# One addition for four blocks' sums, one short tile per super, and split first-layer products in a two-layer CIN tower

**Profile.** One profiled execution on the slowest core, in us unless ns is written; L12 is line 12 of the kernel. 1 busy time (PEld: TensorE's weight loads), 2 busy tenths in 40 slices (PEclk: granted clock), 3 DMA queues, 4 the chain that ended last, 5 costly groups with the idle time before them and its releaser, 6 DMA issues.

```text
span 882.3 us, 14394 instructions
## 1 busy us (share of the span) xinstructions
PE 850.2 (96%) x3550; PEld 662.3 (75%) x3550; DVE 803.3 (91%) x2648; ACT 681.3 (77%) x2277; POOL 714.3 (81%) x646
## 2 busy tenths in 40 slices
PE   2698999999999999999999999999999999999997
PEld 2376777777777777777777777777777777777775
DVE  3389999999999999999999999999999999999965
ACT  3476788887878888778888877888888787888861
POOL 6387888888888888889888888888888888777751
PEclk8899999999999999999999999999999999999999
DMA  5890624408071441808044170805317080530000
GB/s 185 182 177 3 154 11 94 71 18 148 3 157 8 95 69 29 136 4 158 7 107 58 39 125 4 161 4 118 46 40 124 4 161 3 128 33 1 1 0 1
DMA packets 87830, 63.30 MB, mean 72 GB/s; under 512 B 72385, under 2 KB 78657, under 8 KB 85826
## 3 DMA queue, kind: packets, MB, share of 16 engines
q1 hardware_dynamic: 81410, 56.74, 34.7%
q0 software_dynamic: 4096, 2.11, 1.5%
q10 hardware_dynamic: 2240, 3.54, 1.2%
HBM read 59.00 MB, written 3.36 MB: 71 GB/s over the span
## 4 chain that ended last, share of the span: by engine, by line
PE 93%; DVE 2%; DMA 2%; SPq 1%; POOL 1%; issue 1%; ACT 0%; DVEq 0%
PE P L788 27%; PE P L792 26%; PE P L791 26%; PE acc L773 6%; PE acc L782 2%; PE acc L781 2%; PE acc L783 2%; DVE acc L669 1%; PE acc L768 1%; POOL gathered L392 1%; DMA R<-x_dram 1%; SPq L334 1%; PE acc L841 1%; PE x_ps L841 0%; DMA x_dram<-x 0%
## 5 line engine op out<-in xcount | busy, mean ns | idle before, releaser
L500 ACT ACTIVATE t<-P,xT 128x128 f32<-128x128 f32 x2048 | 582.3, 375 | 116.6 <-PE P L792 109.8
L402 POOL TENSOR_TENSOR t<-t 128x512 f32<-128x512 f32 x384 | 497.1, 1295 | 116.6 <-ACT t L500 103.8
L669 DVE SCALAR_TENSOR_TENSOR acc<-P,xT,acc 128x128 f32<-128x128 f32 x1664 | 471.9, 342 | 36.1 <-PE P L792 35.6
L788 PE MATMUL P<-w_hi,u_hi 128*128 128x512 f32 x1024 | 434.1, 424 | 9.2 <-ACT t L500 3.8
L792 PE MATMUL P<-w_hi,u_lo 128*128 128x512 f32 x1024 | 401.4, 392 | 0.0
L791 PE MATMUL P<-w_lo,u_hi 128*128 128x512 f32 x1024 | 400.5, 391 | 0.0
L788 PEld LDWEIGHTS P<-w_hi,u_hi 128*128 128x128 f32 x1024 | 192.8, 188 | 77.2 <-DVE s_parts L689 16.0
L791 PEld LDWEIGHTS P<-w_lo,u_hi 128*128 128x128 f32 x1024 | 192.9, 188 | 51.4 <-issue 15.1
L792 PEld LDWEIGHTS P<-w_hi,u_lo 128*128 128x128 f32 x1024 | 192.7, 188 | 42.6
L392 POOL DMA_INDIRECT gathered<-tables,rows x128 | 123.3, 964 | 21.7 <-issue 7.5
L410 POOL TENSOR_TENSOR t_sum<-t 128x256 f32<-128x256 f32 x128 | 94.3, 737 | 10.0
(11 more groups left out here) (95 smaller groups left out, 363.3 us busy)
## 6 DMA issues: line engine op xcount, KB each, us to landing
R<-x_dram SPq DMA_DIRECT2D x60, 512.0 KB, 11.2
X<-x_dram SPq DMA_DIRECT2D x60, 256.0 KB, 4.6
w_raw<-w ACTq DMA_DIRECT2D x8, 256.0 KB, 6.4
gathered<-tables,rows POOLq DMA_INDIRECT x128, 2.5
x_dram<-gathered SPq DMA_DIRECT2D x16, 128.0 KB
xT<-x_dram SPq DMA_DIRECT2D x16, 128.0 KB, 10.9
x_dram<-gathered SPq DMA_DIRECT2D x16, 64.0 KB
R<-x_dram SPq DMA_DIRECT2D x4, 256.0 KB, 4.6
```

The costliest lines, as they stand in the source:

```text
L402: pool.tensor_tensor(total, total, t[:, s, k, :], ALU.add).then_inc(pool_step, 1)
L500: op = act.activation(t[:, b % 2, i, N * j:N * j + N], P[:, a % A_BANKS, N * j:N * j + N], ACT.Copy, scale=x_of(S, e, q, 4 * i + j))
L669: dve.scalar_tensor_tensor(product if step == 4 * HALF - 1 else at, product, x_of(S, e, q, 4 * HALF + step), before, ALU.mult, ALU.add)\
L788: pe.matmul(dst, hi, w1_hi[:, columns], start=True, stop=False)
```

**Timings so far.**

| | before |
|---|---|
| median of three runs | 883.71 us (882.35 to 884.44) |
| profiled execution: its time, its span | 884.15 us, 882.3 us |
| TensorE matmul (PE) busy | 850.2 us, 96% |
| VectorE (DVE) busy | 803.3 us, 91% |
| GpSimd (POOL) busy | 714.3 us, 81% |
| ScalarE (ACT) busy | 681.3 us, 77% |
| chain that ended last, by engine | PE 93%, DVE 2%, DMA 2% |
| line 470, ScalarE rounds a z1 tile, 62 times | mean 600 ns, 45.6 us idle before it, for VectorE's product |
| transfers of R (line 318) | 60 of 512 KB, 11.2 us from issue to landing |

**Computes.**

```python
B, F, D, N = 512, 32, 32, 128          # samples, fields, width of an embedding, filters per layer
e = stack([tbl_f[ids[:, f]] for f in range(F)], axis=1)          # (B, F, D) gathered embeddings
x0 = prev = e
for W in (filter_0, filter_1):         # (F*F, N), (F*N, N)
    z = einsum('bhd,bmd->bhmd', x0, prev).reshape(B, -1, D)      # products of every pair of rows
    prev = relu(einsum('bpd,pn->bnd', z, W))                     # (B, N, D)
    outs.append(prev)
z = concatenate(outs, axis=1).sum(-1)                            # (B, 2N)
h = relu(concatenate([z, dense_ctx], 1) @ W_top1 + b_top1)
y = relu(h @ W_top2 + b_top2) @ W_top3                           # (B, 1)
```

**Modification.**

- The last chain step stays in SBUF instead of going back to PSUM. `acc` now holds the two chains of all four blocks of a chunk, for two chunks; one addition of 128x512 (`add_sums`), one ScalarE relu of 128x512 (`positive`) and, once per super, one reduction over eight blocks (`add_parts`) replace the four `add_sum` and four `add_part` of each chunk. The last chunk keeps an addition per block (`add_block`). A D tile's bank is free after the tile's own four steps.
- From chunk 2 on the short tile z16 holds both chunks of a super on its two halves of the partitions, so that its product, rounding and low part come once per super; TensorE still multiplies once per chunk, with the filter rows of the chunk's half.
- From chunk 2 on all four full tiles are split: three low parts by VectorE, one by GpSimd (`Z1_KIND` "VVVP"). Chunks 0 and 1 take full float32 matmuls.
- ScalarE sorts each super's gathered rows once (`sort_x`), so that all later tiles are read in plain order; the sorted copy is written to DRAM per chunk, an unsorted one apart from it for xT, and the short tile has its own buffer X16.
- The places of all these pieces in the order are set anew.

```diff
-CHAIN = 4 * HALF + 2
+CHAIN = 4 * HALF
-Z1_KIND = "VFVF"
+Z1_KIND = "VVVP"
-Z1_AT = (3, 6, 8, 14)
-Z1_HI_AT = (4, 8, 9, 15)
-Z1_LO_AT = (6, 8, 10, 12)
-Z16_AT = 15
+Z1_AT = (1, 5, 8, 12)
+Z1_HI_AT = (3, 6, 12, 14)
+Z1_LO_AT = (3, 7, 12, 13)
+Z16_AT = 16
 ROUND_AT = 19
-Z16_LO_AT = 20
-L1_AT = (12, 13, 16, 18, 23)
-U_HI_AT = 23
-U_AT = 24
-U_LO_AT = 26
-S1_AT = {(0, 31): 0, (1, 14): 1}
+Z16_LO_AT = 17
+L1_AT = (10, 17, 19, 20, 23)
+U_HI_AT = 22
+U_AT = 23
+U_LO_AT = 27
+S1_AT = {(0, 26): 0, (1, 15): 1}
+SORT_AT = 5
+SUM_AT = 16
+POS_AT = 18
+RED_AT = 18
 def z1_kind(m, k):
-    return "F" if m == 0 else Z1_KIND[k]
+    return "F" if m < 2 else Z1_KIND[k]
+def z16_count(m):
+    return m + 1 if m < 2 else m // 2 + 2
...
+            def sort_x(S):
+                act.wait_ge(gather_done[S % 2], 16 * GATHERS * (S // 2 + 1))
...
+                act.activation(x_sorted[:, S % 2, :, :].rearrange("p e (a q) -> p e a q", q=BLOCKS),
+                               gathered[:, S % 2, :].rearrange("p (a e q) -> p e a q", e=2, q=BLOCKS), ACT.Copy)\
+                    .then_inc(sorted_ready, 1)
+            def positive(c):
+                act.wait_ge(sum_ready, c + 1)
+                if c % 2 == 0:
+                    wait_count(act, parts_ready, c // 2)
+                act.activation(pos[:, c % 2, :], acc[:, c % 2, 0, :], ACT.Relu).then_inc(pos_ready, 1)
...
                 dst = zb[:, :] if kind == "V" else z1[:, k, :]
-                dve.tensor_tensor(in_fours(dst), in_fours(x_ps[:, :]), half_of(R[:, S % 2, k, :], m), ALU.mult)\
-                    .then_inc(z1_product, 1)
+                dve.tensor_tensor(dst, x_ps[:, :], R[:, S % 2, m % 2, k, :], ALU.mult).then_inc(z1_product, 1)
...
             def product_z16(m):
...
-                dve.tensor_tensor(in_fours(x_ps[:, :]), in_fours(x_ps[:, :]), half_of(X[:, S % 2, 1, :], m), ALU.mult)\
-                    .then_inc(z16_ready, 1)
+                dve.tensor_tensor(x_ps[:, :], X16[:, S % 2, 0, :], X16[:, S % 2, 1, :], ALU.mult).then_inc(z16_ready, 1)
...
-                    dve.scalar_tensor_tensor(product if step == 4 * HALF - 1 else at, product,
-                                             x_of(S, e, q, 4 * HALF + step), before, ALU.mult, ALU.add)\
-                        .then_inc(d_step, 1)
-                    if step == 1 and b > 0:
-                        add_sum(b - 1)
-                    if step == 3 and b > 0:
-                        add_part(b - 1)
+                    dve.scalar_tensor_tensor(at, P[:, bank_d(d), N * j:N * j + N], x_of(S, e, q, 4 * HALF + step), before,
+                                             ALU.mult, ALU.add).then_inc(d_step, 1)
...
+            def add_sums(c):
+                dve.wait_ge(d_step, chain_count(BLOCKS * (c + 1) - 1, CHAIN - 1))
+                dve.tensor_tensor(acc[:, c % 2, 0, :], acc[:, c % 2, 0, :], acc[:, c % 2, 1, :], ALU.add).then_inc(sum_ready, 1)
+            def add_parts(S, chunks):
+                dve.wait_ge(pos_ready, 2 * S + chunks)
+                wait_count(dve, s2_summed, S - 1)
+                src = pos[:, 0:chunks, :].rearrange("p e (q n) -> p n (e q)", n=N)
+                dve.tensor_reduce(s2_parts[:, S % 2, :], src, AX.X, ALU.add).then_inc(parts_ready, 1)
...
                 if k == 4:
-                    pe.wait_ge(z16_lo_ready, m + 1)
-                    pe.matmul(acc1[:, :], w016_parts[:, :], z16_parts[:, :], start=False, stop=True).then_inc(l1_step, 1)
+                    pe.wait_ge(z16_lo_ready, z16_count(m))
+                    pe.matmul(acc1[:, :], w016_parts[:, m % 2, :], z16_parts[:, :], start=False, stop=True).then_inc(l1_step, 1)
...
-                    pe.wait_ge(d_step, chain_count(bb, PART if ii == HALF - 1 else 4 * ii + 3))
+                    pe.wait_ge(d_step, chain_count(bb, 4 * ii + 3))
...
```

More of the change, by code:

```diff
@@ L97, in chain_count @@
 def chain_count(block, step):
[L100 to L108, removed]
+    return CHAIN * block + step + 1
 def build_cin_tower(nc, tables, ids, dense_t, w0_a, w0_b, w0_a16, w0_b16, w1, w_top1, w_top1_dense, b_top1,
@@ L130, in build_cin_tower @@
         gathered = sb("gathered", [128, 2, GATHERS * D])
-        x0 = sb("x0", [128, 2, COLS // 4])
+        x_sorted = sb("x_sorted", [128, 2, 2, COLS // 4])
         xT = sb("xT", [128, 2, F, D // 4])
-        X = sb("X", [128, 2, 2, WIDE])
-        R = sb("R", [128, 2, 4, WIDE])
+        X = sb("X", [128, 2, 2, COLS])
+        R = sb("R", [128, 2, 2, 4, COLS])
+        X16 = sb("X16", [128, 2, 2, COLS])
         z1 = sb("z1", [128, 4, COLS])
@@ L146, in build_cin_tower @@
         t_sum = sb("t_sum", [128, 2, 2 * N])
-        acc = sb("acc", [128, 2, 2 * N])
+        acc = sb("acc", [128, 2, 2, BLOCKS * N])
+        pos = sb("pos", [128, 2, BLOCKS * N])
         s2_parts = sb("s2_parts", [128, 2, N])
@@ L154, in build_cin_tower @@
         w0_lo = sb("w0_lo", [128, 4, N], F32R)
-        w016 = sb("w016", [128, N])
-        w016_other = sb("w016_other", [128, N])
-        w016_parts = sb("w016_parts", [128, N], F32R)
+        w016 = sb("w016", [128, 2, N])
+        w016_other = sb("w016_other", [128, 2, N])
+        w016_parts = sb("w016_parts", [128, 2, N], F32R)
         s1 = sb("s1", [128, B])
@@ L187, in build_cin_tower @@
         gather_done = [sem(f"gather_done{p}") for p in range(2)]
-        x0_ready = sem("x0_ready")
+        sorted_ready = sem("sorted_ready")
         x0_written = [sem(f"x0_written{e}") for e in range(2)]
         x0_loaded = [sem(f"x0_loaded{e}") for e in range(2)]
-        x0_other = sem("x0_other")
+        x016_loaded = [sem(f"x016_loaded{e}") for e in range(2)]
         r0_loaded = [sem(f"r0_loaded{half}") for half in range(2)]
         r0_rest = sem("r0_rest")
+        plain_written = sem("plain_written")
         x_written = sem("x_written")
@@ L196, in build_cin_tower @@
         r_loaded = [sem(f"r_loaded{p}") for p in range(2)]
+        x16_loaded = [sem(f"x16_loaded{p}") for p in range(2)]
         xt_loaded = [sem(f"xt_loaded{p}") for p in range(2)]
@@ L225, in build_cin_tower @@
         d_step = sem("d_step")
+        sum_ready = sem("sum_ready")
+        pos_ready = sem("pos_ready")
+        parts_ready = sem("parts_ready")
+        last_sum = sem("last_sum")
         s2_summed = sem("s2_summed")
@@ L255, in build_cin_tower @@
         TAIL3 = P[0:1, ENDS[3], 0:LATE] if D_BANKS == 4 else zb[0:1, 0:LATE]
[L257 to L264, removed]
         def loads(S):
@@ L277, in x_of, with x_rows, load_x16 @@
             return xT[:, S % 2, h, BLOCKS * e + q:BLOCKS * e + q + 1]
+        def x_rows(S, e, f, dims):
+            x = x_dram[S, e, f, :]
+            return bass.AP(tensor=x.tensor, offset=x.offset, ap=dims, runtime_checks=x.runtime_checks)
         def load_x0(eng, quarters):
-            x = x0_dram[0, :, :]
             for k in quarters:
-                eng.dma_start(X[F * k:F * k + F, 0, 0, 0:COLS], x0_dram[0, 0:F, :]).then_inc(x0_loaded[0], 16)
+                eng.dma_start(X[F * k:F * k + F, 0, 0, :], x_dram[0, 0, 0:F, :]).then_inc(x0_loaded[0], 16)
             for half in range(2):
                 for k in quarters:
-                    rot = bass.AP(tensor=x.tensor, offset=x.offset + (4 * k + 2 * half) * COLS,
-                                  ap=[[COLS, F], [COLS, 2], [1, COLS]], runtime_checks=x.runtime_checks)
-                    eng.dma_start(R[F * k:F * k + F, 0, 2 * half:2 * half + 2, 0:COLS], rot).then_inc(r0_loaded[half], 16)
+                    eng.dma_start(R[F * k:F * k + F, 0, 0, 2 * half:2 * half + 2, :],
+                                  x_rows(0, 0, 4 * k + 2 * half, [[COLS, F], [COLS, 2], [1, COLS]])).then_inc(r0_loaded[half], 16)
             for k in quarters:
-                eng.dma_start(X[F * k:F * k + F, 0, 1, 0:COLS], x0_dram[0, WRAP:WRAP + F, :]).then_inc(x0_other, 16)
+                eng.dma_start(X16[F * k:F * k + F, 0, 1, :], x_dram[0, 0, WRAP:WRAP + F, :]).then_inc(x016_loaded[0], 16)
+        def load_x16(eng, S, loaded):
+            for k in range(4):
+                for e in range(2):
+                    at = F * k + WRAP * e
+                    eng.dma_start(X16[at:at + WRAP, S % 2, :, :],
+                                  x_rows(S, e, 0, [[COLS, WRAP], [WRAP * COLS, 2], [1, COLS]])).then_inc(loaded, 16)
         FEW = 2 * GATHERS
@@ L296, in _, with write_plain @@
         def _(sp):
-            def write_x(S):
+            def write_plain(S):
                 sp.wait_ge(gather_done[S % 2], 16 * GATHERS * (S // 2 + 1))
[L300 to L303, removed]
+                sp.dma_start(x_plain[S, :, :].rearrange("f (s c) -> (f s) c", s=4), gathered[:, S % 2, :])\
+                    .then_inc(plain_written, 16)
@@ L305, in load_x, with write_sorted @@
+            def write_sorted(S, e, written):
+                src = x_sorted[:, S % 2, e, :]
+                sp.dma_start(x_dram[S, e, 0:F, :].rearrange("f (s c) -> (f s) c", s=4), src).then_inc(written, 16)
```

(140 more changed lines are left out.)

68 lines of the change are left out of this document (22 added, 46 removed).

**Outcome.** The edit cost 0.55% of the run time.

| | before | after |
|---|---|---|
| median | 883.66 us (7 runs) | 888.58 us (7 runs, 886.3 to 889.44) |
| ratio | | 1.0055, 95% interval 1.0044 to 1.0067 |
| profiled execution: its time, its span | 884.15, 882.3 us | 889.43, 887.6 us |
| VectorE busy | 803.3 us, 91% | 833.9 us, 94% |
| GpSimd busy | 714.3 us, 81% | 767.1 us, 86% |

The kernel got slower by 0.55%. The chain of work that ended last, by engine, has changed hands: it was 93% TensorE.

The account below looks back on a forecast made before the run. The prediction took TensorE to bound the kernel: split products save 9.6 us, chunk 1 gives 0.3 back, and fewer short waits may save more. It predicted 873.5 us, range 867.5 to 880.5.

Parts of the forecast that it names:

- TensorE bounds the kernel: Between 300 and 400 us TensorE is busy all the time at full clock, VectorE 96.45 us of 100.
- a chunk would take about 25.2 us: Per chunk: the time of about 25.2 us that the other engines must keep up with.
- Splitting two more products: TensorE, two products in each of 30 chunks: 0.70 us split against 0.86 full, saving 0.16 each, 9.6 us.
- the short waits of TensorE: TensorE's remaining waits: banks free sooner may remove some, a few tenths of a microsecond per chunk.
- The wide addition takes about as long as a low part: VectorE, each chunk: one addition of four blocks, about as long as a low part of 680 ns.
- VectorE does half a microsecond less per chunk: VectorE's gained and lost work, with the reduction once per super included: about half a microsecond less per chunk.
- The reduction once per super: VectorE, once per super: included in the estimate of about half a microsecond less per chunk, with no size given.
- GpSimd gains an estimated 1.3 us: GpSimd, per chunk: one added subtraction, an estimated 1.3 us.
- both helpers stay below 95%: GpSimd with its subtraction and ScalarE with two roundings and a relu, about 1.9 us: both busy below 95%.
- Banks of D tiles come free sooner: PSUM banks of D tiles: earlier release may remove some short waits, a few tenths of a microsecond per chunk.
- The strongest way to a slower kernel: Tiles 1 to 18: bunched work delays VectorE and ScalarE; TensorE waits 0.6 us per chunk, 19 us in all: 893 us.

**Why the prediction was wrong.**

**The main cause.** The change made VectorE the engine that sets the pace, and it did so through instructions that wait for GpSimd. The wide addition of 128x512 reads both operands from SBUF. While GpSimd works on SBUF too, it takes 1.38 us in one chunk of a super and 2.2 in the other, where it needs 0.68; the short tile's product takes 1.24 instead of 0.69. VectorE went from 96.45 to 99.73 us busy in 100. With the second operand of that addition read from PSUM, and nothing else changed but one wait, the addition took 677 ns in each chunk and the kernel 870.74 us: 17.8 us less than the kernel after the change (888.58), 12.2 less than the kernel before, timed beside it (882.97), and inside the forecast's 867.5 to 880.5. That kernel left the second chain out of the sum; it shows the price of the operand and is no finished remedy. With GpSimd's work cut to 8 columns instead (busy 29.13 us in 100), and both operands still in SBUF, the addition took 681 ns and the kernel 866.64 us.

This accounts for the gain that did not come. The loss itself, 5.3 us in the profiled executions, had two parts: 2.2 us up to VectorE's last sum, and 3.1 us from there to the end, at half the TensorE clock (the last point below).

**Point by point.**

- *"TensorE bounds the kernel", and a chunk would take about 25.2 us.* Right for the kernel before, wrong after. A super of two chunks took 51.43 us, against 51.19 before. With the addition's second operand read from PSUM it took 50.12 us, and TensorE was busy all the time: then the forecast's picture holds.
- *Splitting two more products saves 0.16 us each, 9.6 us in all.* The price was right: a split product took 0.70 us after the change as well. The saving is real, but while VectorE is full nothing of it reaches the end. With the addition short, and so with rests on VectorE, a super was 1.07 us shorter than before (51.19 less 50.12). By the forecast's price 0.64 of that is the split products (4 times 0.16); the other 0.43, about 0.2 per chunk, fits the short waits of TensorE that the forecast put at a few tenths of a microsecond per chunk. Its sum had hardly any of them: 883.7 less 9.6, plus 0.3, is 874.4, and it stood at 873.5.
- *The wide addition takes about as long as a low part, 680 ns, and VectorE does half a microsecond less per chunk.* This is the step that failed. The row it was sized by, a low part, reads one operand from PSUM and one from SBUF; the addition reads two from SBUF, beside GpSimd. The two additions of a super cost about 3.55 us instead of 1.36, and the short tile's product adds 0.55. That is about 2.7 us per super. So instead of 1 us less VectorE had about 1.7 us more to do per super, which is all that it had to spare (3.55 us in 100, or 1.8 per super).
- *The reduction once per super.* It was counted without a row, and still about right: the terms named come to 1.65 us less per chunk, so the half microsecond left for the sum gives the reduction some 1.1 us per chunk. It took 2.0 us for 1024 elements, also with GpSimd's work cut, so 1 us per chunk. It steps 512 bytes between the elements that it sums; half of it, 512 elements in the last super, took 1.06 us, where a reduction of 512 elements that lie side by side took 0.675. The two differ in more than the step: the first writes 128 sums of 4, the second 16 sums of 32. The Trainium skill's page "SBUF — State Buffer" (Door 1: The DMA port swizzle, the note on SBUF "cachelines") says that accesses that go to a new 16-byte line each time pay a penalty; the two rows agree with that, though no run here changed the step alone.
- *GpSimd gains an estimated 1.3 us, and both helpers stay below 95%.* Right: the subtraction took 1.30 us, GpSimd was busy 93.4% and ScalarE 84.9%. But its share was the wrong question: a GpSimd that works 93% of the time is nearly always there to be waited for.
- *Banks of D tiles come free sooner.* Right, and in the new order they must: with the bank of each block's last tile held again until a sum per block, and the new places kept, TensorE waited for that bank in every chunk (0.86 us in one of them) and the kernel took 903.56 us. What the bank is worth by itself no run shows.
- *The strongest way to a slower kernel: bunched work in tiles 1 to 18, 893 us.* It has the right sign, and it is not the cause. The bunched work was all still there in the kernel of 870.74 us, where TensorE was busy all the time. Its mechanism shows only with the bank held, in the kernel of 903.56 us.
- *Not foreseen: the end.* After its last tiles TensorE waited 2.2 us in one stretch for VectorE's last sum; before the change it had waited 0.94 us for a bank and later 1.13 us for that sum. In the profiled execution the granted clock then fell to 0.50, 1.2 GHz, for the last matmuls, and from the last sum to the end it took 12.4 us instead of 9.3. With eight filling matmuls in that wait the clock stayed at 1.00 and the same stretch took 9.4 us; side by side the medians were 887.05 and 889.22 us. Contention is not what made the wait: with GpSimd's work cut it was 2.21 us too. Earlier in the last chunk it does show: one addition and one relu of 128x128 with two SBUF operands took 0.97 and 1.37 us, against 0.28 and 0.29 once GpSimd was done.

**What to carry to other kernels.**

Size a moved instruction by a row with the same kinds of operands in the same memories, and with the same neighbour engine at work; the same shape is not enough. Before an operand moves from PSUM to SBUF on VectorE, look at how busy GpSimd is: two SBUF operands beside a GpSimd at 93% doubled or tripled a 0.68 us addition here, and with one operand in PSUM it took 0.68 us again. When the engine in second place stands at 96%, half a microsecond per chunk decides which engine the kernel belongs to, so count that engine to the same precision as the first.

**What the runs showed of the hardware.**

- A VectorE instruction with two SBUF operands can wait through two GpSimd instructions in a row: 2.21 us from 361.28 to 363.49, through one that ended at 361.69 and one that ended at 362.93. It makes the next GpSimd instruction wait in turn (1.08 us instead of 0.74). Where the same VectorE instruction got in first, at 772.79, it took 0.68 us and the GpSimd addition beside it 1.85 instead of 1.29.
- The gathers do not have this effect: early in the kernel, while GpSimd did nothing but issue gathers, eight subtractions of 128x512 with two SBUF operands took 698 ns on average.
- After a wait of 2.2 us at the end TensorE's granted clock fell to about 0.50 in three profiled executions (the kernel after the change, the one with an operand from PSUM, the one with GpSimd's work cut) and stayed at 1.00 in a fourth, of the same kernel as the first (2.21 us). From the last sum to the end the three took 10.9 to 12.4 us, the fourth 9.3. What decides between them was not found.
